# Causal attention with a fused gated network on one core: the order of the row-maximum tiles, and one score block moved in the last round of each unit

## The diff under test

```diff
--- before.py
+++ after.py
@@ -42,8 +42,11 @@
     for part in range(i // TPC + 1):
         w = min(P * (i + 1) - CH * part, CH)
         TILES += [(i, part, w, (0, 1))] if 2 * w <= CH else [(i, part, w, (0,)), (i, part, w, (1,))]
+
+TILES = [TILES[k] for k in (0, 4, 2, 3, 1, 5, 6, 12, 11, 9, 10, 7, 8, 14, 13, 15, 19, 17, 18, 16)]
 NT = len(TILES)
-LOW_TILES = sum(i < TPC for i, _, _, _ in TILES)
+LOW_TILES = max(k + 1 for k in range(NT) if TILES[k][0] < TPC)
+LATE_TILE = min(k for k in range(NT) if TILES[k][0] >= TPC)
 
 
 STEPS = [(0, (0,)), (0, (1,)), (0, (2, 3))] + [(1, (j,)) for j in range(6)] + [(1, (6, 7))]
@@ -203,6 +206,8 @@
 PAIR_A, PAIR_B, PAIR_C = ((0, 1), (2, 3), (4, 5))
 KEPT = 6
 pair_of, bank_of, before_of = ({}, {}, {})
+
+scores_first = lambda z: z % NR == NR - 1 and steps_at(z) and tiles_at(z)
 holder = {bank: None for bank in range(7)}
 
 
@@ -226,10 +231,13 @@
     now, tiles = (steps_at(z), [('tile', *t) for t in tiles_at(z)])
     s0, s1 = ([('scores', now[0], now[1] + n, p) for p in range(2)] if now else [] for n in range(2))
     early = len(jobs) if now else len(jobs) // 2
-    for what, banks in zip(s0 + s1, (PAIR_A, PAIR_C, PAIR_B, PAIR_B) if tiles else (PAIR_A, PAIR_B, PAIR_A, PAIR_B)):
+    for what, banks in zip(s0 + s1, (PAIR_A, PAIR_C, PAIR_A if scores_first(z) else PAIR_B, PAIR_B) if tiles
+                           else (PAIR_A, PAIR_B, PAIR_A, PAIR_B)):
         pair_of[what] = banks
-    pair_of.update(zip(tiles, (PAIR_B, PAIR_A, PAIR_C, PAIR_C) if now else (PAIR_B, PAIR_C, PAIR_B, PAIR_C)))
-    for what in s0[:1] + tiles[:1] + s0[1:] + tiles[1:2] + s1[:1 if tiles else 2] + tiles[2:3 if now else 2]:
+    pair_of.update(zip(tiles, (PAIR_B, PAIR_B if scores_first(z) else PAIR_A, PAIR_C, PAIR_C) if now
+                       else (PAIR_B, PAIR_C, PAIR_B, PAIR_C)))
+    behind = s1[:1] + tiles[1:2] if scores_first(z) else tiles[1:2] + s1[:1 if tiles else 2]
+    for what in s0[:1] + tiles[:1] + s0[1:] + behind + tiles[2:3 if now else 2]:
         give(what, pair_of[what])
     spare = [0, 1] if tiles else [4, KEPT] if z < NROUND - 1 else [KEPT, 4]
     ends_kept = kept_open or any(j[0] == 'down' for j in jobs)
@@ -1344,7 +1352,7 @@
                 i, part, w, pairs = TILES[k]
                 banks = pair_of['tile', v, k]
                 q, keys = (q_s[v % 2], k_s[v % 2])
-                if k in (0, LOW_TILES):
+                if k in (0, LATE_TILE):
                     pe.wait_ge(sh.qk_in[v % 2][int(k > 0)], 16 * QK_LOADS * (v // 2 + 1))
                 wait_banks(('tile', v, k))
                 masked = len(pairs) == 2
@@ -1500,10 +1508,13 @@
                         weigh(u, s - 1)
                     elif u:
                         weigh(u - 1, NS - 1)
+                if scores_first(z):
+                    scores(u, s + 1, 0)
                 for t in tiles[1:2]:
                     max_tile(*t)
+                if now and not scores_first(z):
+                    scores(u, s + 1, 0)
                 if now:
-                    scores(u, s + 1, 0)
                     if not tiles:
                         scores(u, s + 1, 1)
                     for t in tiles[2:3]:
```

## The computation

```python
xn = layernorm(x)                                   # x: 4 x 1024 x 256, f32
# attention, 16 heads of 16, rotary positions, causal
scores = einsum('bhqd,bhkd->bhqk', rope(Q), rope(K)) * 16 ** -0.5
pattern = softmax(where(causal, lowest, scores))
s = (pattern @ V, heads joined) @ Wo.T
# feed-forward part with Hadamard rotations, 256 -> 1024 -> 256
h = silu(x_gate) * x_up                             # both from fwht(xn * SU_ug)
g = silu(fwht(h * SU_dp) @ W_down.T * Wscale_dp)
out = x + s * g
```

## Where the time went without the edit

| quantity | value |
|---|---|
| time, median of 3 runs | 814.73 us (812.35 to 814.88) |
| profiled execution: its time / its span | 813.83 us / 812.1 us |
| mean granted TensorE clock | 0.998 of full speed |
| TensorE matmul busy (PE) | 789.1 us, 97% of the span |
| VectorE busy (DVE) | 565.2 us, 70% |
| ScalarE busy (ACT) | 499.2 us, 61% |
| GpSimd busy (POOL) | 411.9 us, 51% |
| 270 to 750 us of the span: PE / DVE busy | 473.9 us / 362.8 us of 480 us |

### Its profile

How to read it: one execution, slowest core, us unless ns; L and a number is a source line. 1 busy time by engine, 2 the same in 40 slices (tenths; PEclk the granted TensorE clock), 3 DMA queues, 4 the chain that set the end, 5 groups by cost and what they waited for, 6 DMA issues and landing times. The chain is left out here.

```text
span 812.1 us, 14555 instructions
## 1 busy us (share of the span) xinstructions
PE 789.1 (97%) x5232; PEld 480.9 (59%) x5232; DVE 565.2 (70%) x1022; ACT 499.2 (61%) x686; POOL 411.9 (51%) x471
## 2 busy tenths in 40 slices
PE   9999999999989999999999999999999999999987
PEld 4678788888765455554555555555555554555534
DVE  5776545454676777777877777777777778777637
ACT  4566455463534777666777665677766667666472
POOL 2978678574642463321765434266453236736233
PEclk9999999999999999999999999999999999999999
DMA  9163444354440222333233452334344332445222
GB/s 316 70 201 105 155 156 156 105 134 151 170 119 30 65 70 62 92 102 109 93 110 108 127 170 92 94 107 130 105 123 131 105 96 94 135 123 162 84 83 72
DMA packets 61247, 95.71 MB, mean 118 GB/s; under 512 B 10552, under 2 KB 27640, under 8 KB 61176
## 3 DMA queue, kind: packets, MB, share of 16 engines
q1 hardware_dynamic: 59176, 92.42, 37.2%
q10 hardware_dynamic: 2000, 2.36, 0.8%
HBM read 57.54 MB, written 36.95 MB: 116 GB/s over the span
## 5 line engine op out<-in xcount | busy, mean ns | idle before, releaser
L1547 ACT ACTIVATE probs<-ps 128x1024 f32<-128x1024 f32 (+1 forms) x320 | 292.0, 937 | 101.7 <-PE ps L1377 99.7
L1668 DVE TENSOR_REDUCE mx<-ps 128x4 f32<-128x512 f32 (+1 forms) x192 | 215.4, 1134 | 79.3 <-PE ps L1354 49.8
L1235 POOL TENSOR_SCALAR_AFFINE_SELECT probs<-probs 128x256 f32<-128x256 f32 (+1 forms) x192 | 93.0, 487 | 261.8 <-ACT probs L1547 260.6
L1663 DVE CUSTOM_DVE_ANT_0 ps<-ps,tri 128x384 f32<-128x384 f32 (+1 forms) x256 | 154.5, 647 | 29.3 <-PE ps L1354 28.9
L1399 PE MATMUL ps<-probs,v_ones 128*32 128x512 f32 (+3 forms) x1584 | 157.0, 486 | 0.2
L1377 PE MATMUL ps<-q_s,k_s 64*128 64x512 f32 (+3 forms) x768 | 143.3, 398 | 9.2 <-DVE mx L1663 2.9
L1354 PE MATMUL ps<-k_s,q_s 48*128 48x512 f32 (+3 forms) x768 | 137.3, 382 | 4.1 <-DVE mx L1668 1.6
L1377 PEld LDWEIGHTS ps<-q_s,k_s 64*128 64x128 f32 x768 | 68.2, 184 | 105.5 <-issue 69.1
L1354 PEld LDWEIGHTS ps<-k_s,q_s 48*128 48x128 f32 x768 | 69.5, 184 | 71.4 <-ACT probs L1547 49.7
L330 PE MATMUL ps<-xh,wug_hi 128*128 128x512 f32 x256 | 105.6, 413 | 0.5 <-DVE rot L882 0.4
L385 POOL TENSOR_TENSOR a_sb<-a_sb,u_sb 128x512 f32<-128x512 f32 x64 | 82.6, 1298 | 44.7 <-ACT u_sb L358 23.3
(11 more groups left out here) (150 smaller groups left out, 1054.7 us busy)
## 6 DMA issues: line engine op xcount, KB each, us to landing
scr_qk<-kinds SPq DMA_DIRECT2D x64, 256.0 KB, 2.5
q_s<-scr_qk SPq DMA_DIRECT2D x64, 128.0 KB, 2.8
k_s<-scr_qk SPq DMA_DIRECT2D x64, 128.0 KB, 3.0
scr_heads<-o_raw SPq DMA_DIRECT2D x30, 256.0 KB, 2.1
scr_v<-v_st SPq DMA_DIRECT2D x16, 256.0 KB, 2.9
q_s<-scr_qk SPq DMA_DIRECT2D x64, 64.0 KB, 2.9
k_s<-scr_qk SPq DMA_DIRECT2D x64, 64.0 KB, 3.0
v_raw<-scr_v SPq DMA_DIRECT2D x16, 256.0 KB, 2.8
```

What stands on the lines that cost most here:

```text
L1235: pool.affine_select(out=part, in_=part, compare_op=ALU.is_ge, fill=0.0, base=0, pattern=pattern, channel_multiplier=-1).then_inc(cut, 1)
L1547: act.activation(probs[:, n % 2, p, :, 0:w], ps[:, bank:bank + 2, 0:w], ACT.Exp, scale=SCALE).then_inc(exp_ok, 1)
L1663: last = dve.tensor_tensor_reduce(part_of, part_of, sh.tri[:, CH - w:CH], 1.0, LOWEST, ALU.add, ALU.max, mx[:, v % 2, kind, h, i % TPC:i % ...
L1668: last = dve.tensor_reduce(out[:, :, pairs[0]:pairs[0] + n], ps[:, banks[0]:banks[0] + 2, 0:n * w].rearrange('p e (x k) -> p e x k', x=n), ...
```

## On the chip

Change in run time: -0.34%.

| | before | after |
|---|---|---|
| median of 20 executions each | 814.51 us (811.45 to 817.24) | 811.07 us (810.11 to 815.39) |
| ratio, 95% interval | | 0.9966 (0.9956 to 0.9977) |
| profiled execution: time / span | 813.83 / 812.1 us | 810.57 / 808.8 us |
| mean granted TensorE clock of the profiled execution | 0.998 | 0.999 |

The kernel is 0.34% faster. Measured again beside the kernel before, on the chip of two of the experiments, it took 811.71 against 814.24 us, 0.9973 (0.9961 to 0.9986).

What follows compares the result with a forecast made beforehand. The prediction took TensorE to bound the kernel, busy 473.9 of 480 us, so only its short stops at bank pairs unread by VectorE could change. Terms 3 + 1 - 1 = 3 us saved gave 811.8 us, range 808.0 to 816.0.

Steps and rivals of the forecast that it cites:

- the largest term: Round 1, third scores waiting for pair B behind two custom reads: shorter stops save 3 us in all.
- a term of -1: Round 2, now four 1.23 us reduces instead of three and a short one: may give back 1 us.
- The stop in round 1 costs 0.37 us and 0.25 us of it come back, 3 us in all: Third scores wait for pair B; one reduce replaces two custom reads: 0.25 us each for 11 visible and a few hidden stops.
- Round 2 gives back 1 us, for it now has four full reduces: Round 2: four 1.23 us reduces on VectorE instead of three and a short one may cost 1 us.
- 1 us from the longer tile ahead of the stop at the start of round 2: Start of round 2, pair C: the longer masked tile ahead hides perhaps 0.1 us a unit, 1 us in all.
- The moved scores get nothing: Last round: the moved scores did not wait visibly before, so no saving was counted for them.

## Looking back

### Why the prediction was right in its time and wrong in its place

**The time.** Forecast were 811.8 us, 3 us saved, with a chance of one half for faster by over 0.3%. Measured were 811.07 against 814.51 us, 0.9966 (0.9956 to 0.9977). That the total came within 0.7 us of the measured time is luck: the largest term, 3 us, measured 0.4, a term of -1 was a gain, and only 0.8 of the 3.3 us between the profiled executions lie in the 15 later units that the sum was about; most of the rest lies in the first unit and in the clock, for which it had no term.

**The main cause** is the order of the tiles in the middle of a unit, rounds 2 and 3. With only these reordered the kernel took 811.88 against 814.27 us, 0.9973 (0.9959 to 0.9986), and 514.67 instead of 516.21 us for the 15 later units. The whole change measured 515.40 and 515.51 us there. Round 3 began with two full 512-column tiles; now a narrow tile, with the matmuls that mask it, comes first and a 384-column tile second. From its first weighing to its jobs, the same work in either order, round 3 takes 29.89 us over the 15 units before and 28.85 with the middle rounds reordered (28.81 with the whole change). Round 2 became 3.1 us shorter, while the tile work that was moved out of it takes 2.5 us more at the start of round 3; that is the other 0.6.

What TensorE waits for in round 3 is ScalarE, not VectorE. The third tile of the round is written to the pair of banks that held the second block of scores, and ScalarE still reads that pair for the exponentials. The wait has its mark on the row of the weight load and none on that of the matmul. Timeline of ScalarE and of TensorE's weight load for the third tile of round 3, before:

```profile
344.27 1.94 ACT L1547 ACTIVATE probs<-ps 128x1024 f32<-128x1024 f32 x2 [0.90 <-PE ps L1377]
...
346.26 0.18 PEld L1354 LDWEIGHTS ps<-k_s,q_s 48*128 48x128 f32 x2 [0.28 <-ACT probs L1547]
```

and with the middle rounds reordered:

```profile
341.83 1.94 ACT L1548 ACTIVATE probs<-ps 128x1024 f32<-128x1024 f32 x2 [0.72 <-PE ps L1378]
...
343.81 0.19 PEld L1355 LDWEIGHTS ps<-k_s,q_s 48*128 48x128 f32 x2 [0.17 <-ACT probs L1548]
```

In nine of the 15 units before, this tile starts 0.05 or 0.06 us after the exponentials end, 2.52 to 2.54 us behind the start of the round; VectorE had finished its read for the third scores 0.22 us or more before they started. The other six units start it 0.14 to 0.19 us after the exponentials, and all of the gain from weighing to jobs is in the nine (1.99 to 2.02 us before and 1.88 to 1.90 with the middle rounds reordered, and 2.81 and 2.67 in the last unit; the other six have 1.83 to 1.85 with either order). With the new order the exponentials end as late as before, but TensorE has more tile work ahead of that point (0.91 us from the start of the round to the first weighing before, 1.06 after, in the unit shown), so that less of the wait is spent idle. That is the reading of the timelines; no run changed ScalarE's time.

**"The stop in round 1 costs 0.37 us and 0.25 us of it come back, 3 us in all": the step that failed.** The stop is real, the price is not. With only that exchange (the narrow masked tile against the first custom-read one) the 15 later units took 515.85 us instead of 516.21, and the kernel 813.91 against 814.24 us. Three things were missed. First, the 11 marked stops behind custom reads are not all in round 1: seven are, with a mark of 0.20 or 0.21 us each and 0.70 or 0.71 us from start to start; the other four, of 0.31 or 0.32 us, are ahead of the second block of scores of round 0 (three) and of the last round (one), which this exchange leaves alone. Second, the exchange gives nearly every unit the same distance, also those that had a shorter one. The seven went from 0.70 to 0.52 us, but six units without a mark went from 0.39 to 0.41 up to 0.52. The read is hardly shorter, 1.23 against 1.41 us, and starts later, since the narrow tile has its mask matmuls to wait for: in the unit looked at, the third scores start 2.38 us behind the start of the round in the changed kernel and 2.34 before. What is won is only the tile work that is now done in the wait. Third, the exchange puts a custom-read tile into round 0. Round 0 from its first weighing to its jobs and round 1 from its start to its jobs, together the same work, gained 1.3 us over the 15 units (72.55 instead of 73.88), and the scores and the tile behind the jobs of round 0 gave 1.2 of them back (12.29 instead of 11.13).

**"Round 2 gives back 1 us, for it now has four full reduces": wrong in sign.** Rounds 2 and 3 are where the gain is, 1.5 us in 15 units, some 0.6 of it in round 2 itself. The prediction added up VectorE's work of a round, but VectorE has slack there (362.8 of 480 us busy); what counts is when the pair needed next is free, of ScalarE's reads too, and how much work TensorE has until then.

**"1 us from the longer tile ahead of the stop at the start of round 2": right in direction.** Five of the 15 units have a marked stop there, 0.27 us each before and 0.20 or 0.21 with the middle rounds reordered, 0.3 us in all.

**"The moved scores get nothing": right.** With them alone the kernel took 814.17 against 813.84 us, 0.9998 (0.9981 to 1.0015).

**What the sum did not have: the last round and the first unit.** With the order changed in the last round alone the later units took 516.69 us, 0.5 more, which is the size of the scatter between kernels of one order; but the two places stand out in it: 2.3 us were lost in the last round, and 1.9 won in round 0, whose second block of scores had waited for the last tile of the round before. In the first unit, whose rounds have no scores, TensorE stopped for 0.95 and 0.69 us ahead of two tiles of round 3, two of the three largest stops in front of a tile in the trace before, the very first tile apart; with the change they are 0.30 and 0.55 us. Without the clock, the shorter stops are worth about 0.5 us: between its two pairs of transposes the first unit took 26.54 us in a trace with the old order there and full clock, and 26.03 with the change. With the order mixed in the first unit alone the kernel took 813.96 against 813.84 us, and 0.6 us less once corrected for the clock (standard error 0.3). The stretch 213 to 270 us of the trace before was not looked at in the prediction, which took its waits from 270 us on.

**The clock.** The profiled execution of the kernel before ran a stretch behind those two stops at half clock, 1.7 us lost; that of the changed kernel did not, and this is half of the 3.3 us between the two spans. Over many executions it is less clear. The mean granted clock was 0.9967 in 81 executions of the kernel before (standard error 0.0002) and 0.9981 in 32 of the changed one (0.0003); at 548 us per unit of clock this is 0.8 us. But the changed kernel without the moved scores had 0.9965 in 12 executions, and the one mixed in the first unit only 0.9958, with the same first unit. Of the ten traces, the drop near 240 us is in three of the five with the old order in rounds 2 and 3 of the first unit and in none of the five with the new one; in the other two of the old ones the same stops of 0.95 and 0.69 us left the clock at 1.00. Ten traces are too few to tell. Drops near 260 us and in the last 10 us come with either order.

The Trainium skill, page "TensorE: Matmul & The Clock Gate", Part 1, says that the number of slow matmuls at the start of one and the same kernel differs from run to run. The drops that the ten traces record all lie at 240 us or later, so no run here shows this for the start; but the mean granted clock of the kernel before also differs between executions, 0.991 to 1.000. So of the measured 3.4 us some 1.6 are left without the clock, of which the traces place 0.8 in the later units and 0.5 in the first. Corrected to full clock, the kernel before was at 812.44 us and the changed one at 810.85 beside it; in the first measurement the changed one was at 810.59, but there no clocks of the kernel before are recorded. The rest goes with the clock and with the scatter of executions, and is known by subtraction only. Whether the change spares clock drops or had luck stays open.

### What to carry to other kernels

Where an engine is 97% busy and a change reorders work, the visible idle marks do not price the stops: here they fell from 4.1 to 1.3 us while the 15 later units gained 0.8, and reordering the middle rounds saved 1.5 us while 2.7 us of marks stayed as they were. Before pricing a group of marks, list where each of them stands: four of eleven stood elsewhere than assumed. Look at the rows of the weight loads as well, and at every engine that reads the banks: the wait that mattered most here was for ScalarE and had its mark only there. Take the distance between two landmarks that each unit has once, and compare it over units and traces; it repeated within 0.5 us in 516 between kernels with the same tile order in the later units. Single stretches with the same work in both kernels, summed over the units, repeated better still, mostly within 0.1 us in some 29 between kernels with the same order in that round. And try the parts of a permutation apart: here the middle rounds alone are as good as the whole (811.88 and 811.71 us), and the last round's part wins nothing.

### What the runs showed of the hardware

- A wait of TensorE too short to be shown as idle still costs: scores that did not have to wait started 0.15 us behind the mask matmuls, others 0.28, without a mark on either matmul row. The mark can be on the row of the weight load: 0.28 us ahead of the third tile of round 3 before, 0.17 with the middle rounds reordered, and none on the matmul of that tile.
- On a single core, with one kernel, the mean granted clock went from 0.991 to 1.000 between executions, and the time with it: 548 us per unit, 811.2 to 818.1 us from end to end. The six half-clock pieces near 240 and 260 us in five of the ten traces were 1.7 us of lost clock each, those in the last 10 us were of other sizes, and the six lie behind stretches where TensorE had stopped for 0.5 to 1 us more than once. But not each such stretch has one: in the run with only one exchange of tiles TensorE was idle for 1.5 of 5 us there and kept its clock.

```profile
240.00:245.00 5.00, 3.46 (x16) 2.55 (x16) 5.00 (x11) 0.57 (x2) 0.00 (x0) 1.00 0.45 158
```
